# Moving the tails of the first stage among the next batch's projections, and three shared units into the last stage

## The edit

The tail of batches 0 to 2 no longer follows its own projections: its parts stand between the projections of the next batch, on TensorE, ScalarE and VectorE alike. It uses other PSUM banks there: outputs share the queries' bank, turns share the bank of the x transposes, the output projection shares the ranks' bank. The gates (`u_sb`) and row numbers (`row_b`) are double-buffered. The shared unit leaves these three tails; only the last batch's tail keeps one. The x halves of all seven other units are spilled to DRAM and loaded in the last stage, which runs seven units, three steps per tile, with one bank each for gate and up products (two before) and three accumulators (two before); a tile's adds follow one tile later than before and its result two. The shared weights come from an array of their own into other buffers, and ScalarE's second-batch gates wait for their split. In the expert stage SyncE issues the row load of tile g+2 (into the slot of that tile) before it waits to store tile g, and the loads of the next two experts' weights wait for the first tile's rows.

```diff
-        xsd = nc.dram_tensor("xsd", (NB, 2, P, KC, TS), F32, kind="Internal").ap()
+        xsd = nc.dram_tensor("xsd", (2 * NB - 1, 2, P, KC, TS), F32, kind="Internal").ap()
 
         s_sb = sb("s_sb", [P, NT, H], F32, top)
-        sh_out = sb("sh_out", [P, NB * ST, H], F32, top)
+        sh_out = sb("sh_out", [P, ST, H], F32, top)
...
-        psO, psW, psT = psKV[0], psUG[0], psR
...
+        def psO(i):
+            return psQ if i < LAST else psKV[0]
+
+        def psT(i):
+            return psX if i < LAST else psR
+
+        def psW(i):
+            return psR if i < LAST else psUG[0]
+
+        def u_pair(i):
+            t = i % PAIRS * 2
+            return u_sb[:, i // PAIRS % 2, t:t + 2, :]
+
...
+                    def spill(half):
+                        cols = slice(half * TS, (half + 1) * TS)
+                        sp.wait_ge(xs_ready, b * UB + half * 2 + 2)
+                        sp.dma_start(xsd[b * 2 + half, 0], f32(xs_hi[:, :, cols])).then_inc(spilled[half], 16)
+                        sp.dma_start(xsd[b * 2 + half, 1], f32(xs_lo[:, :, cols])).then_inc(spilled[half], 16)
+
                     next_x(0)
                     next_x(1)
-                    sp.wait_ge(xs_ready, b * UB + 2)
-                    sp.dma_start(xsd[b, 0], f32(xs_hi[:, :, 0:TS])).then_inc(spilled, 16)
-                    sp.dma_start(xsd[b, 1], f32(xs_lo[:, :, 0:TS])).then_inc(spilled, 16)
+                    spill(0)
                     next_x(2)
                     next_x(3)
+                    if b < NB - 1:
+                        spill(1)
...
                 def gates(n):
+                    if n == UB:
+                        act.wait_ge(wsh_ready, 1)
                     for s in range(S):
...
+                normalise(1)
                 for b in range(NB):
-                    n, i, q = b * UB, b * PAIRS, b * STEPS
+                    n, i = b * UB, (b - 1) * PAIRS
                     more = b < NB - 1
 
-                    normalise(n + 1)
+                    def meanwhile(k):
+                        if k == 1:
+                            logits(n + 1)
+                        if k == 4:
+                            low_x(n + 2)
+                        if k == 7:
+                            normalise(n + 3)
+
                     if b:
-                        routing_weights(b - 1)
+                        mean_square(i)
                     logits(n)
                     low_x(n + 1)
                     normalise(n + 2)
+                    if b:
+                        mean_square(i + 1)
+                        inverse_norms(b - 1, 0, meanwhile)
+                        normed(i)
+                    else:
+                        for k in range(RSQRT_LINKS):
+                            meanwhile(k)
+                    logits(n + 2)
+                    low_x(n + 3)
+                    if b:
+                        mean_square(i + 2)
+                        normed(i + 1)
+                        routing_weights(b - 1)
                     if more:
                         statistics(n + UB)
-                    logits(n + 1)
-                    low_x(n + 2)
-                    normalise(n + 3)
-                    if more:
                         statistics(n + UB + 1)
-                    logits(n + 2)
-                    low_x(n + 3)
-                    if more:
-                        statistics(n + UB + 2)
                     logits(n + 3)
                     choose(b)
                     if more:
+                        statistics(n + UB + 2)
+                    deal(b)
+                    if more:
                         statistics(n + UB + 3)
-
-                    keep_heads(b)
-                    deal(b)
-                    hidden(q)
-                    low(q)
-                    mean_square(i)
-                    hidden(q + 1)
-                    low(q + 1)
-                    mean_square(i + 1)
-                    inverse_norms(b, 0, lambda k: hidden(q + 2) if k == 5 else low(q + 2) if k == 10 else None)
-                    mean_square(i + 2)
-                    hidden(q + 3)
-                    normed(i)
-                    low(q + 3)
-                    normed(i + 1)
-                    mean_square(i + 3)
-                    inverse_norms(b, 1, lambda k: hidden(q + 4) if k == 5 else low(q + 4) if k == 10 else None)
-                    normed(i + 2)
-                    normed(i + 3)
+                    if b:
+                        mean_square(i + 3)
+                        inverse_norms(b - 1, 1, lambda k: None, more)
+                        normed(i + 2)
+                        normed(i + 3)
+                    else:
+                        inverse(slice(NSQ, NSQ + TB))
                     if more:
                         normalise(n + UB)
-                    hidden(q + 5)
-                    low(q + 5)
-                    if more:
                         low_x(n + UB)
-                    else:
-                        link(nc.vector.tensor_tensor(route["count"][:, :], before[:, :], ebase[:, :], ALU.subtract))
-                        link(tile_tables(nc, link, start, ebase, route, tmp))
+                        normalise(n + UB + 1)
+                    keep_heads(b)
+
+                hidden(0)
+                low(0)
+                mean_square(LAST)
+                hidden(1)
+                low(1)
+                mean_square(LAST + 1)
+                inverse_norms(NB - 1, 0, lambda k: hidden(2) if k == 5 else low(2) if k == 10 else None)
+                mean_square(LAST + 2)
+                hidden(3)
+                normed(LAST)
+                low(3)
+                normed(LAST + 1)
+                mean_square(LAST + 3)
+                inverse_norms(NB - 1, 1, lambda k: hidden(4) if k == 5 else low(4) if k == 10 else None)
+                normed(LAST + 2)
+                normed(LAST + 3)
+                hidden(5)
+                low(5)
+                link(nc.vector.tensor_tensor(route["count"][:, :], before[:, :], ebase[:, :], ALU.subtract))
+                link(tile_tables(nc, link, start, ebase, route, tmp))
...
                 def queries(n):
-                    if n % UB:
+                    b, u = n // UB, n % UB
+                    if n:
                         pe.wait_ge(q_ready, n)
-                    elif n:
-                        pe.wait_ge(h_made, n // UB * STEPS)
+                    if b:
+                        pe.wait_ge(p_done, (b - 1) * PAIRS + min(u + 2, PAIRS))
...
                 def turn(i):
+                    b, j = i // PAIRS, i % PAIRS
                     pe.wait_ge(at_ready, i + 1)
-                    if i % PAIRS:
+                    if i:
                         pe.wait_ge(aT_ready, i)
+                    if i >= LAST:
+                        pe.wait_ge(rank_read, NB)
+                        pe.wait_ge(s_done, LAST)
                     else:
-                        pe.wait_ge(rank_read, i // PAIRS + 1)
+                        pe.wait_ge(xs_ready, min((b + 2) * UB + (j >= 2), NUNIT))
                     for s in range(2):
                         for k in range(KC):
-                            last = nc.tensor.transpose(psT[:, (s * KC + k) * P:(s * KC + k + 1) * P],
-                                                       u_sb[:, i % PAIRS * 2 + s, k * P:(k + 1) * P], ident[:, :])
+                            last = nc.tensor.transpose(psT(i)[:, (s * KC + k) * P:(s * KC + k + 1) * P],
+                                                       u_pair(i)[:, s, k * P:(k + 1) * P], ident[:, :])
...
                 transpose_x(0)
                 pe.wait_ge(w_split, 1)
                 for b in range(NB):
-                    n, i, q = b * UB, b * PAIRS, b * STEPS
-                    for u in range(2):
-                        keys_values(n + u)
-                        if b == 0 and u == 0:
-                            pe.wait_ge(w_done, 1)
-                        gates(n + u)
-                        transpose_x(n + u + 1)
-                        queries(n + u)
-                        key_value_sums(n + u)
+                    n, i = b * UB, (b - 1) * PAIRS
+                    keys_values(n)
+                    if b:
+                        outputs(i)
+                    else:
+                        pe.wait_ge(w_done, 1)
+                    gates(n)
+                    transpose_x(n + 1)
+                    if b:
+                        outputs(i + 1)
+                    key_value_sums(n)
+                    gates(n + 1)
+                    transpose_x(n + 2)
+                    queries(n)
                     gates(n + 2)
                     transpose_x(n + 3)
+                    if b:
+                        outputs(i + 2)
+                    keys_values(n + 1)
+                    gates(n + 3)
+                    queries(n + 1)
+                    key_value_sums(n + 1)
                     keys_values(n + 2)
```

(267 more changed lines are left out.)

156 lines of the change are left out of this document (73 added, 83 removed).

## The computation

```python
# x: (4, 1024, 256) float32, 4096 tokens; 16 heads of 16; E = 16 experts, top 4, inner size 176; shared inner size 704
xn = layernorm(x)
q, k = relu(xn @ Wq) / 4, relu(xn @ Wk) / 4
v, u = xn @ Wv, silu(xn @ Wu)
kv = einsum('bhlk,bhlv->bhkv', k, v)              # per batch of 1024 tokens and head
o = srms_norm(einsum('bhlk,bhkv->bhlv', q, kv)) * u   # norm over the 16 of a head
s = o @ Wo
shared = (silu(xn @ gS.T) * (xn @ uS.T)) @ dS.T * sigmoid(xn @ sgate_w.T)
topk_w, topk_ids = top_k(softmax(xn @ gate_w.T), 4)
for e in range(16):
    coef = sum(where(topk_ids == e, topk_w, 0))
    acc += ((silu(xn @ g_e.T) * (xn @ u_e.T)) @ w2_e.T) * coef
out = x + s * silu(shared + acc)
```

## Baseline

| what | value |
|---|---|
| time, median of 3 runs | 791.51 us (790.81 to 794.38) |
| the profiled execution's own time, and its span | 793.95 us, 792.0 us |
| mean granted TensorE clock | 0.933 of full speed |
| busy over the span: TensorE, VectorE, ScalarE, GpSimd | 654.2, 496.6, 347.0, 383.4 us |
| first stage, about | 0 to 297 us |
| expert stage, stretch 318 to 600 us | TensorE busy 268.52 of 282.00 us, clock 1.00 |
| last stage, about | 609 to 792 us |
| last stage, a shared unit's multiply and low-part subtract on VectorE (128x512) | 685 ns and 693 ns each |

### Its profile

The page is one execution under the profiler, slowest core; times in us unless marked ns, Lnnn a source line. Parts: engine busy times, 40 slices in busy tenths (PEclk is TensorE's granted clock), DMA queues, the critical chain, the costliest instruction groups (busy, mean ns, idle before and its releaser), DMA issues. The chain is left out here.

```text
span 792.0 us, 17384 instructions
## 1 busy us (share of the span) xinstructions
PE 654.2 (83%) x4516; PEld 603.5 (76%) x4517; DVE 496.6 (63%) x1284; ACT 347.0 (44%) x777; POOL 383.4 (48%) x464
## 2 busy tenths in 40 slices
PE   3999999999999914999999999999994976667620
PEld 2988989898898814999999889989994865555520
DVE  7557458447545773766767667767773477665655
ACT  3334633643553422555555555555553333223321
POOL 1747417607714663333333333333501777777772
PEclk9999999999999966999999999999997998889865
DMA  7413422432233634445454454455445566554453
GB/s 259 147 48 114 151 83 97 146 111 86 101 133 131 222 115 146 133 155 169 153 192 146 139 186 156 148 170 164 131 133 179 180 206 207 147 150 130 151 152 93
DMA packets 81559, 116.01 MB, mean 146 GB/s; under 512 B 8688, under 2 KB 67056, under 8 KB 81520
## 3 DMA queue, kind: packets, MB, share of 16 engines
q1 hardware_dynamic: 67072, 72.13, 27.8%
q0 software_dynamic: 14448, 43.40, 17.3%
HBM read 63.33 MB, written 52.17 MB: 146 GB/s over the span
## 5 line engine op out<-in xcount | busy, mean ns | idle before, releaser
L1427 POOL DMA_INDIRECT ye<-yg,row x128 | 130.7, 1021 | 72.0 <-issue 38.7
L1080 POOL CAST w_hi<-w_raw 128x256 fp32r<-128x256 f32 x75 | 33.1, 482 | 167.9 <-PE e_psD L978 162.5
L335 POOL DMA_INDIRECT xg<-w_raw,row_b x64 | 65.3, 1021 | 69.6 <-DVE row_b L539 47.7
L335 POOL DMA_INDIRECT xg<-xn,row_b x64 | 64.9, 1015 | 55.7 <-DVE row_b L539 36.8
L990 ACT CAST e_hm_s<-e_hm 64x256 fp32r<-64x256 f32 x71 | 28.9, 406 | 100.9 <-PE e_psD L978 100.9
L1293 PE MATMUL e_psX<-ident,rows 128*128 128x128 f32 x288 | 45.0, 280 | 31.2 <-DVE rows L1276 23.3
L1085 POOL TENSOR_TENSOR w_lo<-w_raw,w_hi 128x256 fp32r<-128x256 f32 (+1 forms) x75 | 60.6, 838 | 1.2
L1293 PEld LDWEIGHTS e_psX<-ident,rows 128*128 128x128 f32 x288 | 33.2, 142 | 34.2 <-DVE rows L1276 23.7
L1262 DVE TENSOR_TENSOR x_lo<-e_psX,x_hi 128x512 f32 (+1 forms) x72 | 49.8, 692 | 11.1 <-ACT x_hi L1217 8.9
L1567 PE MATMUL s_psD<-wsh_hi,h_hi 128*128 128x256 f32 x96 | 19.2, 330 | 40.9 <-ACT h_hi L1463 40.8
L1004 DVE TENSOR_TENSOR e_hm<-e_psM,e_sgm 64x256 f32<-64x256 f32 x71 | 30.3, 426 | 34.6 <-ACT e_sgm L985 31.5
(11 more groups left out here) (237 smaller groups left out, 2349.1 us busy)
## 6 DMA issues: line engine op xcount, KB each, us to landing
ring<-xg SPq DMA_DIRECT2D x75, 256.0 KB, 2.7
yg<-y SPq DMA_DIRECT2D x71, 256.0 KB, 2.2
w_raw<-wffn POOLq DMA_DIRECT2D x15, 640.0 KB, 4.4
xin<-x SPq DMA_DIRECT2D x16, 256.0 KB, 3.2
yg<-zero SPq DMA_DIRECT2D x16, 256.0 KB, 3.5
xg<-zero SPq DMA_DIRECT2D x16, 256.0 KB, 2.2
w_raw<-x SPq DMA_DIRECT2D x16, 256.0 KB, 4.2
out<-w_raw SPq DMA_DIRECT2D x16, 256.0 KB, 2.2
```

Of the source, the lines that this page charges most:

```text
L335: nc.gpsimd.indirect_dma_start(xg, bass.IndirectOffsetOnAxis(ap=row_b[:, t, k:k + 1].bitcast(mybir.dt.uint32), axis=0), xn[b % 2][:, t, :] ...
L1080: last = nc.gpsimd.tensor_copy(w_hi[:, c:c + H], raw[:, c:c + H])
L1427: nc.gpsimd.indirect_dma_start(ye[:, m % YRING, s, k, :], None, yg, bass.IndirectOffsetOnAxis(ap=row4[:, tile_of(m) + s, k:k + 1].bitcast( ...
```

## Expected

TensorE was taken to bound the first and expert stages, the chain of gathers the last stage before the change. Sum: 791.5 - 51 - 3 + 9 = 746.5; predicted 746 us, 8 in 10 between 732 and 764.

## On the chip

Change in run time: -5.3%.

| | before | after |
|---|---|---|
| median, 4 runs each | 792.55 us | 751.26 us (747.54 to 753.13) |
| ratio, with its 95% interval | 1 | 0.9473 (0.9429 to 0.9517) |
| span of the profiled execution | 792.0 us | 749.5 us |
| mean granted TensorE clock | 0.933 | 0.957 |

The account below looks back on a forecast made before the run.

Parts of the forecast that it names:

- First stage: forecast -51: First stage: three shared units leave TensorE, the pace-setter; net 17 us a batch, 51 us in all, all on the path.
- 3 x 23 us of TensorE work: First stage: each of three departing shared units takes about 23 us of TensorE at full clock.
- 6 us of waiting per batch: First stage: without the shared unit as filler, 5 to 6 us of new waiting per batch.
- What follows the last deal stays: First stage's end: the stretch after the last deal is unchanged; its 32 scatters end near 290 us.
- Expert stage: forecast -3: Expert stage: TensorE-bound, 268.5 of 282 us; loads issued ahead of stores save perhaps 3 us.
- Last stage: forecast +9: Last stage: bound before by gathers; seven units and results trailing by two tiles make it about 9 us longer.
- seven units of 24 us: Last stage: seven units take 168 us of TensorE from near 612, ending near 780.
- the close behind TensorE: Last stage, after TensorE's seven units: results trail by two tiles, about 18 us more.
- a slow outcome near 805 us: Whole kernel: tail stalls cancel the first stage's gain, last stage 20 us longer; chance of slower 0.03.

## Afterwards

### Why the prediction held, and which of its terms were off

**The measured outcome and its main cause.** The kernel went from 792.55 to 751.26 us, against a forecast of 746 in a range of 732 to 764. The main cause is the first stage, 51.2 us shorter in the two traces (293.75 to 242.56 us), because three shared units left a stretch in which TensorE was busy 65.36 of 65.8 us a batch, and because the tails went among the next batch's projections. The first alone gives less than half: with the three units taken out and the tails left in place, the kernel took 770.82 us and the first stage ended at 269.6 us, so that 24.1 us came with the units alone and 27.1 with the new place of the tails and what it needs. Of these 27.1, some 15 are waits and some 12 are TensorE's work at a lower clock: 1302 matmul records took 215.4 us busy at a granted clock of 0.90, against 203.7 us at 0.98. The tails moved without taking the units out was not run; the 0.4 us a batch in which TensorE was idle leave it little to gain. The move was paid for in the last stage, which became 21.8 us longer, and an earlier row load in the expert stage brought about 9 us.

That the total came within 6 us of the forecast is in part luck. By the two traces the expert stage with its start gave 10.1 us more than forecast and the last stage cost 12.8 us more; these two misses nearly cancel.

**First stage: forecast -51, measured -51.2.** The forecast took 3 x 23 us of TensorE work off and gave back 6 us of waiting per batch. In the trace TensorE's busy time in the stage fell by 61.6 us (265.3 to 203.7), 20.5 us a unit, and its idle time up to its last matmul rose by 10.7 us (15.7 to 26.4), 3.6 us a unit. Both terms were some 2 to 3 us a unit too large, and cancelled. A unit itself had been sized well: a middle batch of before has 427 matmuls in 65.36 us at full clock, and the window of 130.2 to 176.1 us after has 291 in 42.44 us at full clock, which makes about 22.9 us for a unit (an estimate, as the windows don't hold quite the same work). That the stage lost less is in part the clock, as its first two windows (up to 86.9 us) ran at 0.92 and 0.96, where those of before had 0.96 and 1.00; how large that part is was not measured.

**"What follows the last deal stays": wrong.** The deal is the step that lets a batch's scatters start, and the stretch behind the last one grew from 48.4 to 66.5 us. The last ranks now come ahead of some of the last batch's projections and of half of the batch before's tail, so its scatters start early and end at 221 us, and TensorE (to 230.1) and then VectorE close the stage at 242.6. The per-batch gain was thus larger, 65.8 - 44.3 = 21.5 us a batch and another 5.4 before the first deal, and 18 us of it came back here. The sum came out because TensorE's work, and not the scatters, sets the end of the stage before and after. A deal is a mark inside TensorE's order of work: moving the mark shortens one side and lengthens the other.

**Expert stage: forecast -3, measured -13.1, with the stage's start.** The term for the earlier row loads was too small: 7.4 us of the 13.1 lie between the first copied rows and the last matmul, and 5.7 ahead of them. Saying that TensorE is busy for 268.5 of 282 us left out that the other 13.5 us were waits, and that late rows were behind more than half of them: VectorE had waited 20.5 us for loaded rows and TensorE 7.8 for VectorE's copies. After, these are 2.5 and 1.0 us. With the store order of before put back alone, the kernel took 760.67 us, 9.4 more, and the waits returned (21.7 and 8.5). Holding the loads of the next experts' weights back until the first rows are there brought nothing that can be measured: without that wait the kernel took 750.71 us. It accounts for 2.2 of the 5.7 us ahead of the first rows; the cause of the rest is open.

**Last stage: forecast +9, measured +21.8.** The forecast had seven units of 24 us and 18 us behind them. From its own start at 612 these end at 798, 6 us above the 792 of before, and not the 9 that stand in its sum. Windows of about one unit each show what happened:

```profile
548.08:577.40 29.32, 28.50 (x147) 24.40 (x147) 11.69 (x21) 9.98 (x18) 22.16 (x23) 0.93 0.48 155
577.40:602.16 24.76, 23.88 (x134) 20.68 (x134) 17.28 (x33) 9.97 (x18) 15.75 (x17) 1.00 0.66 212
602.16:626.96 24.80, 23.97 (x135) 20.71 (x135) 17.30 (x33) 9.97 (x18) 15.78 (x17) 1.00 0.67 212
...
701.32:724.00 22.68, 21.20 (x122) 18.45 (x122) 16.40 (x30) 8.84 (x16) 14.27 (x15) 1.00 0.44 128
724.00:749.50 25.50, 0.00 (x0) 0.00 (x0) 16.40 (x34) 4.22 (x8) 8.97 (x9) 0.55 0.38 113
```

TensorE takes 24.8 us a unit and 175.9 us for seven (forecast 168), and 25.5 us pass behind its last matmul (forecast 18). That is 15.4 us more. The forecast's own 186 us for the two, against the 178.8 us from the first shared matmul to the end before, was +7.2; with 15.4 it is the 22.6 us measured.

The step that failed is the close behind TensorE. The forecast put only trailing results there, as if the gathers would keep their own pace beside seven units. But the ring of buffers for gathered rows holds three tiles, a gather waits for the adds of the tile three before, and the adds go at TensorE's pace, 12.4 us a tile, where 128 gathers in 168.5 us are 10.5 us a tile. So GpSimd waited 27.2 us for VectorE:

```profile
L1523 POOL DMA_INDIRECT ye<-yg,row x128: 940/946/1375, 544.1 to 734.5; - x128
...
  DVE f L1597: 27.2, 12
```

The gathers' starts now spread over 190.4 us and not 168.5, which is 21.9 us of the stage's growth; what follows the last gather's start went only from 14.1 to 15.0 us. With the last three units left out, the kernel took 736.27 us, the stretch 187.5 us instead of 201.4, the wait for VectorE 15.0 us, and the gathers 178.0 us; behind the fourth unit none of them waited for VectorE.

The forecast also named a slow outcome near 805 us; with nothing gained in the first stage, 3 us in the second and 20 lost in the last, its parts add up to about 808.

With the three units out and the tails in place, the granted clock was 0.54 in a tail, where TensorE was busy 7.67 of 14.30 us; with the tails among the projections it was 0.96, 1.00 and 1.00 over the three middle batches. TensorE: Matmul & The Clock Gate, of the Trainium skill, says in its Part 1 that "the default state is throttled, and activity releases the throttle". The traces agree.

GpSimd issued all 128 gathers, in 168.5 us before, where none of them waited for VectorE, and in the same 168.5 us in the kernel before with the three units out. That is the floor that these runs show under the last stage. The GPSIMD Engine Reference, of the Trainium skill, calls GpSimd in its Key points the only option for gather DMAs. No run here issues them from another engine.

### What to carry to other kernels

Work moved off a stage bound by an engine is worth its own time only if something else fills the waits that it covered: taking the three units out gave 24 us of the first stage, and interleaving the tails 27 more. Where the work goes, compare its pace with that of the engine that had been the limit; here 24.8 us of TensorE for two tiles met 21.1 us of gathers, and through a ring of three tiles the slower one held the faster. A mark such as the start of a batch's scatters moves with the order of the work, so compare stages from end to end and not only from mark to mark. A stage that seems full, 95% busy, can still lose time to one misplaced wait in a queue that issues both loads and stores: 7.6 of 300.7 us here.

### What the runs showed of the hardware that was not expected

- A tail by itself, with no shared unit in it, cost more than its waits: about 14 us at a granted clock of 0.54 and the next 10 us, though TensorE was busy 8.60 of them, at 0.80. Here a gap in TensorE's work was paid again after the gap: the first stage's 1302 matmul records took 215.4 us busy with the tails in place and 203.7 us with them among the projections.
- GpSimd's row scatters took one batch 43.3 us with their landing, so the first stage's middle batches, 44.4 us apart, should have little left to give through TensorE alone (an argument; no run took more work off).
- Holding back two weight loads of 640 KB shortened the wait for the first rows by only about 2 us (6.0 to 3.8), and none of it reached the end.
